# Expert layer with a transposed first product and copied weights, and products with V from pair 0 in the first attention

## What was changed

In the expert layer the first product is written as four products with `w1` as the stationary operand, so that its result stands transposed in PSUM; the four transposes of a route are gone. The weights of the route's expert are copied by ScalarE into one of two fixed buffers ahead of it. The bias `b1` is loaded as 32 rows of 128 and transposed once, and VectorE adds it, transposed, to 128x512 in PSUM into one of three buffers in SBUF, where ScalarE rectifies it in place. The row slots go from 8 to 16 and the output buffers from 4 to 8. In the first attention the pieces of the products with V begin in pair 0 instead of pair 1, each waits for its own tile of exponentials only, and the copy of the result out of PSUM is put after tile 14 of the same step instead of after tile 0 of the next.

```diff
@@ -1189,8 +1189,8 @@
 
 
 
-L0_MAXT_AT, L0_SHIFT_AT, L0_COPY_AT = 2, 4, 0
-L0_VALUES_AT = (1, 1, 2, 3, 4, 5, 5, 6)
+L0_MAXT_AT, L0_SHIFT_AT, L0_COPY_AT = 2, 4, 14
+L0_VALUES_AT = (0, 1, 2, 3, 5, 5, 6, 6)
 L0_VALUEST_AT, L0_INVERSE_AT = 4, 4
 L0_OT_AT, L0_OUT_AT = 7, 7
 
@@ -1414,11 +1414,11 @@
                                 act.wait_ge(pv_ps.sem, pv_ps.made(m - 2, 0))
                             act.activation(probs[:, i, HALVES * hh + half, k, :], exp_ps[bank(m, at)][:, :], ACT.Exp,
                                            scale=a.scale).then_inc(prob_tile.sem, 1)
-                        if at == L0_COPY_AT and exists(turn, s, OUT_LAG):
-                            act.wait_ge(pv_ps.sem, pv_ps.made(n - OUT_LAG, 0))
-                            if exists(turn, s, OUT_LAG + 1):
-
-                                act.wait_ge(pvT_ps.sem, pvT_ps.made(n - OUT_LAG - 1, 0))
+                        if at == L0_COPY_AT and exists(turn, s, PV_LAG):
+                            act.wait_ge(pv_ps.sem, pv_ps.made(n - PV_LAG, 0))
+                            if exists(turn, s, PV_LAG + 1):
+
+                                act.wait_ge(pvT_ps.sem, pvT_ps.made(n - PV_LAG - 1, 0))
                             act.copy(pv[:, :], pv_bank[:, :]).then_inc(pv_sb.sem, 1)
                         if at == L0_SHIFT_AT and exists(turn, s, 1):
 
@@ -1510,13 +1510,13 @@
 
                         m, i, slot = n - PV_LAG, (s - PV_LAG) % 2, (s - PV_LAG) % RING
                         for piece in [piece for piece in range(2 * NT) if L0_VALUES_AT[piece] == p]:
+                            cols, j = slice(piece // NT * N // 2, (piece // NT + 1) * N // 2), piece % NT
+                            pe.wait_ge(prob_tile.sem, prob_tile.made(m, HALVES * (NT + j) + 1))
                             if piece == 0:
                                 pe.wait_ge(v_loaded[slot], nth(turn, s - PV_LAG, 16))
-                                pe.wait_ge(prob_tile.sem, prob_tile.made(m, TILES - 1))
                                 if exists(turn, s, OUT_LAG):
 
                                     pe.wait_ge(pv_sb.sem, pv_sb.made(m - 1, 0))
-                            cols, j = slice(piece // NT * N // 2, (piece // NT + 1) * N // 2), piece % NT
                             for h in range(HG):
                                 ins = pe.matmul(pv_bank[h * HEAD_ROWS:h * HEAD_ROWS + L0_V, cols], vs[:, slot, j, h, :],
                                                 probs[:, i, h, j, cols], start=(j == 0), stop=(j == NT - 1))
@@ -1786,7 +1786,7 @@
                 projections(b)
 
 
-DEPTH, SLOTS = 4, 8
+DEPTH, SLOTS, MID_DEPTH = 8, 16, 3
 W_REST_AT = 4
 
 
@@ -1805,7 +1805,9 @@
         logits_bank, rank_bank = mid_bank, y_bank[1]
         r, last_b = g.router, B - 1
         w1, w2 = sb("w1", [P, E_, F_]), sb("w2", [P, E_, FT, D])
-        b1, b2 = sb("b1", [P, E_, F_]), sb("b2", [P, E_, D])
+        b1, b2 = sb("b1", [P, E_, FT]), sb("b2", [P, E_, D])
+        b1_rows = ctx.enter_context(nc.sbuf_tensor("b1_rows_e", [E_ * FT, P], F32))
+        b1T_ps = sem("b1T_ps")
         gate_w, gate_b, col, rows, zeros = r.gate_w, r.gate_b, r.col, r.rows, r.zeros
         below, ones, pref, region, upto, steps, routes = r.below, r.ones, r.pref, r.region, r.upto, r.steps, r.routes
         stats, mv = sb("stats", [P, NT, 6]), sb("mv", [P, NT, 2])
@@ -1819,8 +1821,8 @@
         past, owner, first = sb("past", [P, ROUTES, E_]), sb("owner", [P, ROUTES]), sb("first", [P, ROUTES])
         table, tails = sb("table", [P, 2, ROUTES], I32), sb("tails", [P, E_], I32)
         got = sb("got", [P, SLOTS, ROW])
-        oneT, mid = sb("oneT", [P, 2, P]), sb("mid", [P, 2, F_])
-        midT, y = sb("midT", [P, 2, FT, P]), sb("y", [P, DEPTH, D])
+        oneT, w1_now = sb("oneT", [P, 2, P]), sb("w1_now", [P, 2, F_])
+        midT, y = sb("midT", [P, MID_DEPTH, FT, P]), sb("y", [P, DEPTH, D])
 
         own, experts_in, zeroed = sem("own"), sem("experts_in"), sem("zeroed")
         made = lambda name, per=1: Product(sem(name), per)
...
@@ -1848,8 +1850,7 @@
         def _(sp):
             sp.dma_start(w1[:, :, :], ins["L0_ffn_w1"].rearrange("e p f -> p e f")).then_inc(experts_in, 16)
             sp.dma_start(w2[:, :, :, :], ins["L0_ffn_w2"].rearrange("e (f p) d -> p e f d", p=P)).then_inc(experts_in, 16)
-            sp.dma_start(b1[:, :, :].rearrange("p e f -> p (e f)"),
-                         ins["L0_ffn_b1"].rearrange("e f -> (e f)").partition_broadcast(P)).then_inc(experts_in, 16)
+            sp.dma_start(b1_rows[:, :], ins["L0_ffn_b1"].rearrange("e (f p) -> (e f) p", p=P)).then_inc(experts_in, 16)
             sp.dma_start(b2[:, :, :].rearrange("p e d -> p (e d)"),
                          ins["L0_ffn_b2"].rearrange("e d -> (e d)").partition_broadcast(P)).then_inc(experts_in, 16)
             sp.dma_start(w_qkv[:, :], ins["L1_attn_w_qkv"]).then_inc(w_qkv_loaded, 16)
@@ -2002,12 +2003,15 @@
             destine(B - 1)
             tabulate()
             dve.wait_ge(experts_in, 64)
+            dve.wait_ge(b1T_ps, 1)
+            did(dve.tensor_copy(b1[:, :, :].rearrange("p e f -> p (e f)"), midT_bank[0][:, 0:E_ * FT]))
+            settle()
             expert = {}
 
             def lay_out(i):
                 dve.wait_ge(oneT_ps.sem, oneT_ps.made(i, 0))
                 if i >= 2:
-                    dve.wait_ge(mid_ps.sem, mid_ps.made(i - 2, 0))
+                    dve.wait_ge(midT_ps.sem, midT_ps.made(i - 2, 0))
                 dve.tensor_scalar(oneT[:, i % 2, :], zT_bank[i % 2][:, 0:P], col[:, 0:1], col[:, 1:2], ALU.mult,
                                   ALU.add).then_inc(oneT_sb.sem, 1)
 
@@ -2017,11 +2021,11 @@
                     lay_out(i + 1)
                 if i < ROUTES:
                     expert[i] = dve.value_load(table[0:1, 1, i:i + 1], min_val=0, max_val=E_ - 1)
-                    dve.wait_ge(mid_ps.sem, mid_ps.made(i, 0))
-                    if i >= 2:
-                        dve.wait_ge(midT_ps.sem, midT_ps.made(i - 2, 0))
-                    dve.tensor_tensor(mid[:, i % 2, :].unsqueeze(1), mid_bank[i % 2][:, :].unsqueeze(1), b1[:, bass.ds(expert[i], 1), :],
-                                      ALU.add).then_inc(mid_sb.sem, 1)
+                    dve.wait_ge(midT_ps.sem, midT_ps.made(i, 0))
+                    if i >= MID_DEPTH:
+                        dve.wait_ge(y_ps.sem, y_ps.made(i - MID_DEPTH, 0))
+                    dve.tensor_tensor(midT[:, i % MID_DEPTH, :, :].unsqueeze(1), midT_bank[i % 2][:, :].rearrange("p (a f t) -> p a f t", a=1, f=FT),
+                                      bc(b1[:, bass.ds(expert[i], 1), :], P), ALU.add).then_inc(mid_sb.sem, 1)
                 if W_REST_AT <= i < W_REST_AT + W_PIECES:
                     piece = i - W_REST_AT
                     dve.wait_ge(w_first.sem, w_first.made(0, piece))
@@ -2046,11 +2050,22 @@
             act.wait_ge(w_scaled, 1)
             for i in range(W_PIECES):
                 act.copy(g.w_qkv[0][:, w_piece(i)], w_qkv[:, w_piece(i)]).then_inc(w_first.sem, 1)
+            act.wait_ge(experts_in, 64)
+            act.wait_ge(table_ready, 1)
+
+            def weights(i):
+                expert = act.value_load(table[0:1, 1, i:i + 1], min_val=0, max_val=E_ - 1)
+                if i >= 2:
+                    act.wait_ge(midT_ps.sem, midT_ps.made(i - 2, 0))
+                act.copy(w1_now[:, i % 2, :].unsqueeze(1), w1[:, bass.ds(expert, 1), :]).then_inc(w1_ready.sem, 1)
+
+            weights(0)
             for i in range(ROUTES):
-                act.wait_ge(midT_ps.sem, midT_ps.made(i, 0))
-                if i >= 2:
-                    act.wait_ge(y_ps.sem, y_ps.made(i - 2, 0))
-                act.activation(midT[:, i % 2, :, :].rearrange("p f t -> p (f t)"), midT_bank[i % 2][:, :], ACT.Relu).then_inc(midT_sb.sem, 1)
+                if i + 1 < ROUTES:
+                    weights(i + 1)
+                act.wait_ge(mid_sb.sem, mid_sb.made(i, 0))
+                here = midT[:, i % MID_DEPTH, :, :].rearrange("p f t -> p (f t)")
+                act.activation(here, here, ACT.Relu).then_inc(midT_sb.sem, 1)
 
         @block.tensor
         def _(pe):
@@ -2090,6 +2105,7 @@
                 rank(b)
             pe.matmul(logits_bank[0][:, 0:E_], ones[:, :], before[:, T, :], start=True, stop=True).then_inc(counted, 1)
             pe.wait_ge(experts_in, 64)
+            pe.transpose(midT_bank[0][:, 0:E_ * FT], b1_rows[:, :], g.ident[0:E_ * FT, 0:E_ * FT]).then_inc(b1T_ps, 1)
             pe.wait_ge(table_ready, 1)
 
             def one_transpose(i):
@@ -2102,23 +2118,17 @@
 
             def first_product(i):
                 pe.wait_ge(oneT_sb.sem, oneT_sb.made(i, 0))
+                pe.wait_ge(w1_ready.sem, w1_ready.made(i, 0))
                 if i >= 2:
                     pe.wait_ge(mid_sb.sem, mid_sb.made(i - 2, 0))
-                pe.matmul(mid_bank[i % 2][:, :].unsqueeze(1), oneT[:, i % 2, :], w1[:, bass.ds(expert[i], 1), :], start=True,
```

(20 more changed lines are left out.)

## The program it belongs to

```python
hn = _layernorm(x, ln1_g, ln1_b)
q, k, v = (hn @ wq + bq), (hn @ wk + bk), (hn @ wv + bv)     # 16 heads of 8
scores = jnp.einsum('bhqd,bhkd->bhqk', q, k) / jnp.sqrt(jnp.float32(D))
o = jnp.einsum('bhqk,bhkd->bhqd', jax.nn.softmax(scores, axis=-1), v)
x = x + (o @ wo + bo)
hn2 = _layernorm(x, ln2_g, ln2_b).reshape(-1, h)
idx = jnp.argmax(hn2 @ gate_w + gate_b, axis=-1)              # 8 experts
mid = jax.nn.relu(jnp.einsum('th,ehf->etf', hn2, w1) + b1[:, None, :])   # h 128, f 512
y = jnp.einsum('etf,efh->eth', mid, w2) + b2[:, None, :]
x = x + y[idx, jnp.arange(hn2.shape[0])]
```

## Where the time went without the edit

| | us |
|---|---|
| median of 3 executions | 1964.28 (1963.99 to 1965.07) |
| profiled execution | 1971.45 |
| its span | 1969.7 |

### Profiler output for the unedited kernel

The page is one execution under the profiler, slowest core; times in us unless marked ns, Lnnn a source line. Parts: engine busy times, 40 slices in busy tenths (PEclk is TensorE's granted clock), DMA queues, the critical chain, the costliest instruction groups (busy, mean ns, idle before and its releaser), DMA issues. The chain is left out here.

```text
span 1969.7 us, 48105 instructions
## 1 busy us (share of the span) xinstructions
PE 1733.4 (88%) x18438; PEld 740.2 (38%) x18438; DVE 1569.2 (80%) x2889; ACT 1310.2 (67%) x2776; POOL 1120.2 (57%) x740
## 2 busy tenths in 40 slices
PE   6528856999999974986998999999999999999997
PEld 3327732233333353663442333333333333333334
DVE  7953467999999833547878999999999999999973
ACT  4502234789989932225884777888888878888885
POOL 8813542000100035331133988999999999989995
PEclk9869877799999975998997999999999999999998
DMA  2230036111111052117995323323223232232311
GB/s 49 33 55 3 1 100 241 40 50 40 49 40 50 23 177 71 50 48 256 367 405 164 88 73 81 86 68 88 73 81 87 66 88 75 78 83 70 87 29 43
DMA packets 194487, 180.14 MB, mean 91 GB/s; under 512 B 58740, under 2 KB 155124, under 8 KB 194052
## 3 DMA queue, kind: packets, MB, share of 16 engines
q1 hardware_dynamic: 185860, 170.01, 29.3%
q0 software_dynamic: 2944, 7.10, 1.1%
q10 hardware_dynamic: 5504, 0.73, 0.2%
HBM read 101.16 MB, written 75.26 MB: 90 GB/s over the span
## 5 line engine op out<-in xcount | busy, mean ns | idle before, releaser
L1038 ACT ACTIVATE probs_l<-exp_l 128x512 f32<-128x512 f32 x1024 | 575.6, 595 | 177.4 <-PE exp_l L1077 171.6
L976 DVE TENSOR_REDUCE maxima_l<-max_l 128x1 f32<-128x512 f32 x1024 | 640.1, 683 | 32.9 <-PE max_l L1122 32.9
L952 POOL TENSOR_TENSOR part_sums_l<-probs_l 128x1024 f32<-128x1024 f32 x256 | 604.1, 2360 | 91.7 <-ACT probs_l L1038 78.8
L1077 PE MATMUL exp_l<-q_stack_l,k_stack_l 100*128 100x512 f16 x1024 | 392.0, 384 | 3.3 <-ACT probs_l L1038 2.9
L1122 PE MATMUL max_l<-k_stack_l,q_stack_l 96*128 96x512 f16 x1024 | 386.8, 388 | 4.6 <-DVE pv_bank_l L968 3.8
L1361 DVE TENSOR_REDUCE maxima_l<-max_l 128x1 f32<-128x512 f32 x512 | 317.0, 682 | 16.7 <-PE max_l L1465 16.5
L1415 ACT ACTIVATE probs_l<-exp_l 128x512 f32<-128x512 f32 x512 | 279.3, 600 | 42.5 <-PE exp_l L1478 37.1
L1093 PE MATMUL pv_bank_l<-probs_l,v_ring_l 128*32 128x512 f32 x2048 | 273.9, 607 | 0.5 <-ACT probs_l L1038 0.5
L1077 PEld LDWEIGHTS exp_l<-q_stack_l,k_stack_l 100*128 100x128 f16 x1024 | 98.4, 97 | 395.0 <-ACT probs_l L1038 363.8
L1297 POOL TENSOR_SCALAR rstd_l<-squares_l 128x4 f32<-128x4 f32 x7 | 1.6, 235 | 344.6 <-ACT junk_l L1400 344.6
L958 POOL TENSOR_TENSOR part_sums_l<-part_sums_l 128x512 f32<-128x512 f32 x128 | 163.1, 1274 | 10.0
(11 more groups left out here) (303 smaller groups left out, 2454.9 us busy)
## 6 DMA issues: line engine op xcount, KB each, us to landing
scratch_qk_l<-parts_g SPq DMA_DIRECT2D x128, 256.0 KB, 9.4
q_stack_l<-scratch_qk_l SPq DMA_DIRECT2D x192, 128.0 KB
k_stack_l<-scratch_qk_l SPq DMA_DIRECT2D x192, 128.0 KB
scratch_v_l<-v_g SPq DMA_DIRECT2D x16, 1024.0 KB
v_ring_l<-scratch_v_l SPq DMA_DIRECT2D x64, 256.0 KB, 3.3
scratch_stack_l<-parts_c SPq DMA_DIRECT2D x16, 384.0 KB, 3.5
q_stack_l<-scratch_stack_l SPq DMA_DIRECT2D x64, 96.0 KB, 2.2
k_stack_l<-scratch_stack_l SPq DMA_DIRECT2D x64, 96.0 KB, 2.3
```

The source lines that it names most:

```text
L952: pool.tensor_tensor(part_sums[:, i, h, :, :], probs[:, i, h, 0:2, :], probs[:, i, h, 2:4, :], ALU.add).then_inc(pair_sum.sem, 1)
L976: dve.reduce_max(maxima[:, s % 2, at % NT, at // NT:at // NT + 1], max_bank(n, at)[:, :], AX).then_inc(max_taken.sem, 1)
L1038: act.activation(probs[:, i, at // NT, at % NT, :], exp_ps[at % 2][:, :], ACT.Exp, scale=a.scale).then_inc(prob_tile.sem, 1)
L1077: pe.matmul(exp_ps[at % 2][:, :], ks[0:SHIFT_ROW + HG, slot, h, k * P:(k + 1) * P], qs[0:SHIFT_ROW + HG, slot, h, :], start=True, stop=Tru ...
```

## Forecast, written ahead of the run

TensorE was taken to set the expert stage's pace and VectorE to limit the first attention. 1964.3 - 20 (transposes) - 1 (fetch waits) + 1 (bias) - 4 (attention) = 1940 us; range 1927 to 1951.

## Timing with the edit

Change in run time: -1.6%.

The changed kernel takes 1932.99 us (median of four executions, 1931.98 to 1934.06) against 1964.67 us before (1963.99 to 1969.48): ratio 0.9836, 95% interval 0.9819 to 0.9853, 31.7 us less. The profiled execution took 1934.06 us, its span 1932.2 us. The two profiled spans differ by 37.5 us, 5.8 us more than the timed medians; the experiment with the bias also loaded as before shows where that excess sits.

The account below looks back on a forecast made before the run.

Parts of the forecast that it names:

- the 20 us: Expert routes: removing the four transposes cuts TensorE's period from 2.56 to 2.05 us, over 40 routes 20 us gained.
- the fetch waits: Expert routes: sixteen slots let fetches run further ahead, so waits for rows should go; 1 us gained.
- The one wait of 0.17 us: Wait for fetched rows in the one expert route shown; expected to go with sixteen slots rather than grow.
- TensorE's sum: TensorE's work per expert route after the change: 0.20 + 0.95 + 0.90 = 2.05 us.
- The first product in four pieces: Expert routes: four 128x128 products with their own weights estimated at 0.90 to 0.97 us, as now.
- Copy and rectification: ScalarE's two operations per expert route: 2 x 0.60 = 1.2 us plus register load and waits, still under 2.05 us.
- The bias: Transpose and copy of the expert bias: a cost of about 1 us.
- The attention: First attention: spreading the products with V wins back part of VectorE's idle time, at most 14 to 16 us; 4 counted.
- The feared cost: First attention: earlier wait for the copy holds TensorE 0.8 us more per step, 32 x 0.8 = 26 us, making 1970 us.

## Review

### Why the total was right and its main term was not

**The main cause.** The change makes the kernel 31.7 us faster (1964.67 to 1932.99 us), and 27 us of that come from the expert routes, where two limits were lifted together. One is TensorE's work per route: without the four transposes it falls from 2.30 to 1.89 us in the steady part. The other is the ring of row slots: a slot is fetched again only when its rows have been worked on and sent, and with eight slots the routes took 2.56 to 2.59 us whether TensorE's work was the old or the new. The four combinations, all with the attention of before:

| | 8 slots | 16 slots |
|---|---|---|
| old first product with transposes | 1964.3 us | 1953.6 us |
| first product transposed | 1962.4 us (worked out) | 1937.1 us |

The kernels with eight slots have four output buffers and those with sixteen have eight; the buffers are taken up below. The worked-out number is the run of the changed kernel with eight slots and four output buffers, 1958.27 us, plus the 4.1 us that the attention is worth; only this shift is an inference. The new product alone brings about 2 us (its executions spread by 7 us), the longer rings alone 10.7 us, both 27.1 us. Seen from the other end, the new product is worth 16.5 us once there are sixteen slots, near the 40 x 0.41 = 16.4 us that TensorE saves in its own work, and the slots are worth 25.3 us once the product is new.

**The forecast of the total.** 1940 us was forecast with a range of 1927 to 1951 us; 1933 us was measured. It held because the change has both parts, though the prediction saw only one of the two limits; that the total came so near is partly luck.

**The step that failed: what the 20 us hang on.** The prediction read the period of a route, 2.56 us, as TensorE's own pace, came to 2.05 us by removing the transposes, put 20 us on that, and gave the slots 1 us for the fetch waits. In the changed kernel with eight slots the 20 us are not there: its routes take 2.56 us, TensorE's row transpose waits 13.7 us for rows between 778 and 850 us, and the kernel takes 1958.3 us. In the kernel before with sixteen slots and eight output buffers and nothing else changed, routes take 2.28 us and the kernel 10.7 us less, not 1. The one wait of 0.17 us in the route that was looked at was no small residue; it was the sign of a ring that ran at its limit. The trace of before could have told it: from 750 to 880 us the fetch queue waited 42.6 us, 24 times, for sends to land, TensorE's row transpose waited for rows 9 times between 778 and 850 us, and a route whose rows were there in time took 2.30 us (807.25 to 809.55) where the mean was 2.59. After the change the queue's wait is 15.1 us, and no row transpose between 778 and 850 us waits for rows.

**Why the ring is so long, and why its pace hardly knows TensorE's work.** Rows are transposed two routes ahead of the first product, and the second product comes two routes behind it. VectorE's order adds one route more: by the program it adds the bias to a result only behind its work on the first product of the route three further on, so in the changed kernel with eight slots a second product done by 810.74 us had its bias added at 812.66 and was sent at 813.22. From its row transpose to its send a slot is thus held for five routes and 2.48 us. To this come 2.99 us from the send to the next fetch (2.2 us until the send has landed, the rest the fetch queue's own steps) and 1.93 us from the fetch to the row transpose. In all that is five routes and 7.4 us. Five of the eight slots go to the five routes, and the 7.4 us have to fit in the other three: an estimate from these times is 7.4 / 3 = 2.5 us for a route. In the trace of before the same parts, read from the slot fetched at 802.87 and again at 822.78 us, are 1.89, 2.44 and 2.97 us, which gives 2.4 us, though TensorE has four transposes more to do; measured were 2.59 us there and 2.56 us here, and the 0.1 to 0.2 us above the estimates are not accounted for. With sixteen slots the estimate is 7.4 / 11 = 0.7 us, well under TensorE's 1.89 us, so the ring no longer binds. By this count, adding the bias of a result one route earlier would free a slot sooner too; that was not tried.

The Trainium skill, page "DMA: Bandwidth & Descriptors", section "Anatomy of one DMA — SWDGE (gpsimd) path", puts the fixed cost of such a transfer at about 2.0 us, mostly the receipt of the write. The sends' median of 2.2 us from issue to landing agrees with the size; how it divides no run here shows.

**Output buffers.** The change also doubles them from four to eight. With four of them and sixteen slots the kernel took 1933.5 us, with eight of them and eight slots 1958.8 us, against 1958.3 us with four and eight: in the changed kernel they carry nothing. In the kernel before they were not changed apart from the slots.

**TensorE's sum.** 2.05 us per route were forecast: 0.20 from the start of the row transpose to that of the first product, and 0.95 and 0.90 for the products. Measured were 0.11, 0.89 and 0.89 in the steady part and 1.94 on average. The 0.20 and the 0.96 behind the 0.95 came from a route that followed a wait; the wait itself, 0.17 us, lies ahead of the row transpose and was not in the 0.20. The first product in four pieces costs nearly what it cost in one (0.89 against 0.86 us), as forecast. The timed gain of the expert part, 27 us where 20 were counted net of the bias, holds the whole 7 us by which the total was missed.

**ScalarE.** Copy and rectification were forecast at 1.2 us a route, under the pace. They take 0.62 and 0.63 us, 1.25 of the 1.94 us of a route, and from 764 to 842 us no wait of the first product for its weights shows. That step held.

**The bias.** One microsecond was charged for its transpose and copy. The changed kernel that also loads the old 2 MB broadcast took 1932.6 us, so the smaller load gains nothing measurable; the charge itself was not measured alone.

**The attention.** 4 us were forecast, a share of VectorE's idle time that was set and not worked out, and 4.1 us measured: with the old attention put back into the changed kernel it took 1937.1 us. VectorE's wait for scores fell from 12.5 to 9.8 us in 280 us, and the 32 steps from 330.8 to 326.6 us. The feared cost, TensorE held in every step by the earlier copy for 26 us in all, did not come: in the same 280 us TensorE idled 1.7 us ahead of the products with V, against 0.5 us before. Which part of the new schedule gives the gain is open, so how near the 4 us came is partly luck.

### What to carry to other kernels

Where a queue of transfers feeds a pipeline through a ring of buffers, work out the ring's limit beside the engines'. Part of a slot's round passes at the pipeline's own pace (here five routes) and part takes a fixed time (here 7.4 us); the fixed part divided by the slots that are left, here 8 - 5 = 3, is the shortest period that the ring allows. If it comes near the period that the trace shows, taking work off the busiest engine buys little until the ring is longer, and a busy share of 98% on that engine does not refute it. Dividing the time between two fetches of one slot by the number of slots tells nothing: it gives the period in any ring, bound or not. The sign is a queue that waits for sends to land together with short waits of the first consumer, spread over the stage; the queue's wait alone is none, as 15.1 us of it are left after the change.

When a change lifts two limits at once, time each alone before crediting either: here 2 and 10.7 us alone made 27 us together.

### What the hardware showed beyond that

TensorE had looked fully used in the stage before (39.10 us busy of 40 from 817 to 857 us) though 0.3 us of each route could be taken out by slots alone. In the timeline before, from 800 to 826 us, 0.96 us lie between the start of the first product and that of the transposes in the routes that followed a stop of TensorE, and 0.86 us in the others; with sixteen slots and the same instructions it is 0.86 us throughout the stretch looked at. So a price read from a route right after a wait was 0.1 us too high; why that row stretched is not shown.

Four products of 128x128 with their own weights took 0.89 us where one product of 128x512 took 0.86 us, all in 32-bit floats.

In the changed kernel the fetches landed after a median of 1.8 us with eight slots and with sixteen, though the core's transfers ran at 52 GB/s with eight (790 to 840 us) and 63 GB/s with sixteen (790 to 830 us).
